# Adjacency loads from the 96th on: two outstanding at most

**Profile.** How to read it: one execution, slowest core, us unless ns; L and a number is a source line. 1 busy time by engine, 2 the same in 40 slices (tenths; PEclk the granted TensorE clock), 3 DMA queues, 4 the chain that set the end, 5 groups by cost and what they waited for, 6 DMA issues and landing times.

```text
span 857.4 us, 21809 instructions; the slowest of 8 cores (847.3 to 857.4 us)
## 1 busy us (share of the span) xinstructions
PE 727.6 (85%) x9383; PEld 697.2 (81%) x9383; DVE 629.7 (73%) x1097; ACT 661.5 (77%) x723; POOL 159.4 (19%) x215
## 2 busy tenths in 40 slices
PE   1378899987888889999888869999899978898993
PEld 0278799887877779999877869999898978898993
DVE  3599988657576576966676476886779457999977
ACT  2477699876767679888687777989798876999962
POOL 2575411002011020111210020110202002012011
PEclk9589999999999999999999999999999999999997
DMA  8999999999999999999999999999999999999600
GB/s 136 87 79 78 88 82 87 88 86 88 87 87 86 84 87 87 87 88 87 88 86 86 84 87 87 86 84 87 87 87 85 88 87 87 86 87 88 62 2 12
DMA packets 20543, 70.99 MB, mean 83 GB/s; under 512 B 3552, under 2 KB 3680, under 8 KB 20320
## 3 DMA queue, kind: packets, MB, share of 16 engines
q0 software_dynamic: 18432, 67.12, 93.2%
q1 hardware_dynamic: 1792, 2.43, 1.1%
q10 hardware_dynamic: 224, 0.07, 0.0%
HBM read 270.66 MB, written 0.26 MB: 316 GB/s over the span
## 4 chain that ended last, share of the span: by engine, by line
DMA 43%; PE 23%; DVE 20%; ACT 8%; issue 6%; SPq 1%; POOL 0%; DVEq 0%; POOLq 0%; ACTq 0%
DMA adj_sb<-adj_t 40%; PE acc L592 22%; ACT minus_sb L731 7%; DVE plus_sb L855 4%; DVE minus_sb L848 4%; DMA w_t_sb<-w_t 3%; DVE stage L913 1%; DVE sum_part L1141 1%; DVE stage L910 1%; DVE plus L1031 1%; DVE stage L896 1%; PE acc L636 1%; DVE stage L909 1%; DVE w_pair L1127 1%; DVE stage L870 0%
## 5 line engine op out<-in xcount | busy, mean ns | idle before, releaser
L731 ACT ACTIVATE minus_sb<-u_rows,uv 128x1024 int8<-128x1024 f32 (+1 forms) x576 | 563.1, 1047 | 97.3 <-PE acc L592 83.0
L592 PE MATMUL acc<-plus,plus_sb 128*128 128x195 bf16 x4480 | 437.4, 250 | 85.0 <-DVE plus_sb L855 82.3
L592 PEld LDWEIGHTS acc<-plus,plus_sb 128*128 128x128 fp8e4 x4480 | 383.5, 98 | 109.5 <-issue 103.8
L592 PE MATMUL acc<-minus,minus_sb 128*128 128x130 f16 x4544 | 315.3, 222 | 0.0
L592 PEld LDWEIGHTS acc<-minus,minus_sb 128*128 128x128 fp8e4 x4544 | 288.5, 99 | 0.6
L848 DVE TENSOR_TENSOR minus_sb<-minus_sb,adj_sb 128x1024 int16<-128x1024 int16 x224 | 162.8, 729 | 138.4 <-DMA adj_sb<-adj_t 126.7
L855 DVE TENSOR_TENSOR plus_sb<-adj_sb,minus_sb 128x1024 int16<-128x1024 int16 x224 | 158.3, 708 | 19.9 <-PE acc L592 19.5
L408 POOL DMA_DIRECT2D adj_sb<-adj_t x112 | 58.3, 523 | 587.7 <-DVE plus_sb L855 573.9
L731 ACT ACTIVATE minus_sb<-u_rows,other_uv 128x1024 int8<-128x1024 f32 x48 | 52.0, 1143 | 17.5 <-PE acc L592 15.0
L848 DVE TENSOR_TENSOR minus_sb<-minus_sb,own_adj 128x1024 int16<-128x1024 int16 x60 | 47.4, 796 | 4.5 <-ACT minus_sb L731 4.4
L855 DVE TENSOR_TENSOR plus_sb<-own_adj,minus_sb 128x1024 int16<-128x1024 int16 x56 | 39.7, 709 | 11.6 <-PE acc L592 11.6
(11 more groups left out here) (176 smaller groups left out, 399.1 us busy)
## 6 DMA issues: line engine op xcount, KB each, us to landing
adj_sb<-adj_t POOLq DMA_DIRECT2D x112, 512.0 KB, 28.7
own_adj<-adj_t POOLq DMA_DIRECT2D x16, 512.0 KB, 16.1
x_sb<-x_rows SPq DMA_DIRECT2D x1, 1024.0 KB, 16.8
x_sb<-x_rows SPq DMA_DIRECT2D x1, 768.0 KB, 10.1
x_sb<-x_rows SPq DMA_DIRECT2D x1, 256.0 KB, 4.9
out<-stage SPq DMA_DIRECT2D x1, 256.0 KB, 3.0
a_row<-a_row ACTq DMA_DIRECT2D x1, 64.0 KB, 5.3
w_ext<-w SPq DMA_DIRECT2D x2, 16.0 KB, 15.9
```

The costliest lines, as they stand in the source:

```text
L592: ins = nc.tensor.matmul(acc[:, bank + b // per_bank, place:place + cols], masks[:, j, column:column + P], parts[:, first + j, :, :].rearr ...
L731: ins = nc.scalar.activation(rows_view(t, minus_slot(t))[:, j, :], row, ACT.Sign, bias=v)
```

**Old kernel.**

| | us |
|---|---|
| median of 3 runs | 857.55 (856.65 to 858.24) |
| span of the profiled execution, slowest core (core 4) | 857.4 |
| spans of the other seven cores | 847.3 to 854.9 |
| TensorE matmuls busy | 727.6 (85%) |
| ScalarE busy | 661.5 (77%) |
| VectorE busy | 629.7 (73%) |
| load queue, share of 16 engines' span | 93.2% |
| chain that ended last: adjacency loads | 40% |
| chain that ended last: TensorE matmuls of the masks | 22% |

**Task.**

```python
def _L0_gnn_ref(h, adj, a):
    e = h @ a[:D, :] + (h @ a[D:, :]).T
    e = jnp.where(e > 0, e, ALPHA * e)                   # ALPHA = 0.2
    scores = jnp.where(adj > 0, e, MASK_VAL)
    return jax.nn.relu(jax.nn.softmax(scores, axis=1) @ h)

def _L1_gnn_ref(x, adj_matrix, W, a):
    h = x @ W
    e = jax.nn.leaky_relu(f1[:, None] + f2[None, :], NEG_SLOPE)   # 0.01
    e = jnp.where(adj_matrix > 0, e, MASK_FILL)
    return jax.nn.elu(jax.nn.softmax(e, axis=1) @ h)

x = _layernorm(x + _L0_gnn_ref(x, adj, L0_gnn_a))
x = _layernorm(x + _L1_gnn_ref(x, adj, L1_gnn_W, L1_gnn_a))
```

**Patch.** From load 96 on, `load(n)` waits for load n - 2 in place of load n - 8; the wait for the slot stays. The semaphore and the value waited for follow from the number of that load.

```diff
+END_LOADS, AT_END = 96, 2
...
             def load(n):
 
-                if n >= LOADS:
-
-                    pool.wait_ge(adj_loaded[n % LOADS], 16 * (n // LOADS))
+                behind = AT_END if n >= END_LOADS else LOADS
+                if n >= behind:
+
+                    pool.wait_ge(adj_loaded[(n - behind) % LOADS], 16 * ((n - behind) // LOADS + 1))
```

**Estimate beforehand.** Waits on adjacency loads were taken to bound the kernel from near 600 to about 706 us, then TensorE, VectorE and ScalarE. Earlier landings gave 857.5 - 2.5 = 855.0 us, between 849 and 864.

**Outcome.** The kernel now needs 1.2% more time.

| | before | after |
|---|---|---|
| median, us (4 runs each, same chip) | 857.19 (856.65 to 858.24) | 867.31 (866.73 to 869.50) |
| after / before | | 1.0122, interval 1.0103 to 1.0142 |
| span of the profiled execution, slowest core, us | 857.4 (core 4) | 864.9 (core 0) |
| spans of all cores, us | 847.3 to 857.4 | 859.1 to 864.9 |
| load queue, share of 16 engines' span | 93.2% | 92.8% |

The change costs 1.2%, about 10 us. The experiments further down ran on chips on which the kernel before takes longer as well (862.90 and 862.03 us), so each is compared by its ratio to the kernel before on the same chip (chip 0 or chip 3). A ratio and its 95% interval are worked out from the single executions, and a ratio is not exactly the quotient of the two medians beside it.

A forecast was written before the change was run, and what follows sets the result against it.

The forecast's parts named there:

- The step that failed: Loads from 96 on: free slots stay unissued some 16 us longer, at no cost while every DMA engine has bytes to move.
- That the chain runs through loads until about 706 us, and through compute behind: From near 600 us: landings count fully to about 706 us, only in part behind, where TensorE, VectorE and ScalarE carry the chain.
- That the DMA engines share one rate, so that the whole holds it: Adjacency loads: a pausing DMA engine lends its rate to those behind, so the whole rate, 87 GB/s, should hold.
- The gain of 2 to 3 us from that: Landings of capped loads: come earlier by about half of the engines' 3 to 5 us lag, 2 to 3 us.
- The way to the other side: Up to 706 us: early DMA engines run dry, share 1.02 to 0.97, adding 5 us: 863 us; slower given 0.32.

**Why the prediction was wrong.**

The forecast was 855 us with a range of 849 to 864, and the kernel takes 867.31. The change lets at most two loads of the adjacency be in flight from load 96 on; this limit is what "the limit" means below.

**The main cause.** GpSimd issues the loads and, in the same program order, forms the minus parts for layer 1. The new wait holds load 124 to 783.9 us, against 770.5 before, and the parts that stand behind it start at 784.4 in place of 771.1 (slowest core of each kernel). ScalarE's copy of the accumulator needs them and idles 9.5 us; VectorE and TensorE idle 10.2 and 8.5 us behind it. From that copy to the end the slowest cores of both kernels need 77.3 and 77.4 us, so the delay there is the delay of the span. As means of the eight cores, the copy idles 9.7 us for the parts and the span grows by 10.3 us. Two changes to the place of the parts confirm it. With the new wait untouched and only these parts moved two loads ahead, the ratio to before was 1.0024, against 1.0122 for the change where it was first measured and 1.0092 on another chip; with all three such pieces moved it was 0.9995 (0.9969 to 1.0021). With the parts behind load 126 in the kernel before, two loads later than they stood and without the new wait, the kernel took 0.38% longer (0.10 to 0.65%).

**The step that failed.** The prediction said that free slots "stay unissued for some 16 us longer, which costs nothing so long as every DMA engine always has bytes to move". The delay was sized well: a load's time from issue to landing fell from 27.5 to 12.1 us, 15.4 us less. The condition was nearly met too, at 85 GB/s against 87. But the delay was booked on the slots alone, and it cost 9.5 us at ScalarE's copy in place of nothing. The instruction that waits stands in an engine's queue, and all that the engine does behind it waits too. The diff does not touch `minus_parts`; the loop that calls `load(n)` has it one line further down.

**That the chain runs through loads until about 706 us, and through compute behind.** True of the kernel before, and it made the prediction look at the first hundred microseconds. The loss arose after them, in the stage where a delay of the loads was thought to count only in part. Near 620 and 720 us the same copies idle 3.7 and 3.1 us for the same reason, and TensorE does not wait for them there.

**That the DMA engines share one rate, so that the whole holds it.** Only in part, and the row that it was read from shows as much: near 808 us the six engines that were still busy moved more each than in the full stretch, about 8 GB/s against 5.4, but 49 GB/s together where sixteen had moved 87. With the limit the rate between 620 and 680 us is 85 GB/s against 87 before. VectorE waits 27.6 us for loads against 27.5, and over the eight cores 27.6 to 30.4 against 24.9 to 32.5. At the end the engines do finish closer together, the share falling from 0.90 to 0.06 between 811 and 813 us, where it fell from 0.82 to 0.08 between 804 and 809 before.

**The gain of 2 to 3 us from that.** No run shows it. The closer landings did not shorten VectorE's waits for loads. The kernel that keeps the limit and has the parts in time takes 0.9995 of the time of before; 2.5 us would be 0.9971, which the interval from 0.9969 to 1.0021 just holds. The spans averaged over the eight cores and all executions speak against it: 855.8 us in ten executions with the limit, 855.9 in fourteen of the kernel before on the same chip.

**The way to the other side** that the prediction named, early engines running dry at a cost of 5 us, was not the cause. Its sign was right and its 863 us came nearer to the result than the forecast, by luck. Part of its premise came true: the kernel with the same limit and the parts moved shows the load queue at a share of 0.99 and 83 GB/s between 600 and 710 us, against 1.02 and 87 before, where 0.97 had been feared. Its whole time shows no loss with it.

**What is left open.** The spans of the profiled executions differ by 7.5 us, the medians by 10.1 us. The smaller figure compares the slowest core of each, and before that was one core 2.5 us behind the next; the mean over the eight cores grows by 10.3 us. What the two shorter waits near 620 and 720 us cost is not settled. With them and the limit to the end the time was 0.24% over before, without them -0.05%, with intervals that overlap; with them and the limit lifted from load 118 on, the mean span was 857.9 us against 857.8, which speaks for next to nothing. Nor is it settled what the slightly lower rate costs by itself: a loss of up to 0.21% stays within the interval.

**What to carry to other kernels.**

A wait added before a DMA issue is a wait added before everything that follows it on the issuing engine: here parts behind a held load began 13.4 us later. Before limiting how far loads run ahead, list what else that engine does in the loop and by when it is needed; work placed "behind load n" is placed at a time only as long as load n goes out at that time. If the limit is wanted, move such work forward by about as many loads as the limit takes off the lead: here some 4.8 in flight became 2, and moving it two loads ahead gave the time of before, with a wait of 0.8 to 3.0 us left at the copy.

**What the runs showed that was not expected.**

Two loads of 512 KB in flight nearly fill the 16 DMA engines of a core, in this kernel: 85 GB/s against 87 with some five in flight. The quickest landing with the limit was 9.7 us and the median 12.1, which is twice the 6 us that a load takes at that rate, so there was hardly time in which nothing was queued.

The pause cost TensorE its clock as well. Windows of the changed kernel, core 0 (busy PE, PEld, DVE, ACT, POOL, then granted clock, DMA share, GB/s):

```profile
779.00:781.00 2.00, 1.84 (x24) 1.60 (x21) 0.00 (x0) 0.00 (x0) 0.00 (x0) 1.00 0.93 82
781.00:789.00 8.00, 0.00 (x0) 0.00 (x0) 0.93 (x3) 1.37 (x4) 3.34 (x4) 0.70 1.02 86
789.00:791.00 2.00, 1.68 (x16) 1.69 (x17) 1.93 (x5) 2.00 (x4) 0.56 (x1) 0.50 1.05 92
791.00:793.00 2.00, 2.00 (x16) 1.86 (x14) 1.79 (x7) 2.00 (x4) 0.00 (x0) 0.50 1.00 86
793.00:795.00 2.00, 2.00 (x23) 1.95 (x21) 1.93 (x4) 2.00 (x5) 0.00 (x0) 0.65 0.97 92
795.00:797.00 2.00, 1.98 (x25) 1.77 (x24) 1.78 (x8) 2.00 (x5) 0.50 (x1) 1.00 1.00 88
```

TensorE was busy at a granted clock of 1.00 until 781 us and stood still from there to 789. From 789 to 793 us its granted clock was 0.50, the 1.2 GHz level, and from 795 on 1.00 again, the 2.4 GHz level; sixteen 128x195 matmuls took 2.82 us there against 1.54 before the pause. The Trainium skill, "TensorE: Matmul & The Clock Gate", section "What's actually happening", names these two levels and says that an idle array drops to the lower one; the windows agree. Here this was free: from ScalarE's copy to the end took the same 77 us with and without it. In the trace VectorE's instructions follow one another from 788 to 802 us without a wait for TensorE.
